# A mixture-of-experts layer: the gathered rows arrive transposed by the DMA instead of by TensorE

**Trace summary.** How to read it: one execution, slowest core, us unless ns; L and a number is a source line. 1 busy time by engine, 2 the same in 40 slices (tenths; PEclk the granted TensorE clock), 3 DMA queues, 4 the chain that set the end, 5 groups by cost and what they waited for, 6 DMA issues and landing times.

```text
span 1809.5 us, 57021 instructions
## 1 busy us (share of the span) xinstructions
PE 1629.6 (90%) x15775; PEld 1428.5 (79%) x15776; DVE 1201.1 (66%) x4195; ACT 1062.1 (59%) x2040; POOL 927.8 (51%) x827
## 2 busy tenths in 40 slices
PE   1125999999999999999999999999999999999997
PEld 0014888787888888888888887887888888889996
DVE  7986777676767677676767676676767776433332
ACT  5563666565656566565666565565656666555553
POOL 5774555455555455454555554554545554533333
PEclk9999999999999999999999999999999999999999
DMA  6552444343444434343444444343434444533232
GB/s 213 177 183 84 87 91 94 77 94 80 94 95 88 93 82 94 83 97 74 94 83 92 92 93 93 79 91 89 86 83 96 91 82 82 122 55 49 49 52 27
DMA packets 138632, 165.34 MB, mean 91 GB/s; under 512 B 15088, under 2 KB 127920, under 8 KB 138160
## 3 DMA queue, kind: packets, MB, share of 16 engines
q0 software_dynamic: 51168, 70.16, 22.7%
q1 hardware_dynamic: 87120, 90.85, 17.4%
HBM read 71.35 MB, written 89.61 MB: 89 GB/s over the span
## 4 chain that ended last, share of the span: by engine, by line
PE 88%; DVE 6%; issue 3%; DMA 1%; POOL 0%; SPq 0%; ACT 0%; POOLq 0%; DVEq 0%; ACTq 0%
PE ps L903 40%; PE psy L1016 39%; PE ps_xt L988 3%; PE psa L903 3%; PE psa L954 2%; DMA records<-rec,dest 1%; DVE xin L887 1%; DVE xs L587 1%; DVE w_all L848 1%; DMA b_bc<-in_L_ffn_b 0%; DVE rec L715 0%; DVE s_a L688 0%; DVE rec L714 0%; DVE rec L601 0%; DVE amax L879 0%
## 5 line engine op out<-in xcount | busy, mean ns | idle before, releaser
L459 POOL DMA_INDIRECT out<-res,tok x270 | 460.0, 1704 | 738.2 <-DVE res L841 620.2
L903 PE MATMUL ps<-xt,w_all 128*128 128x256 f16 x6480 | 752.4, 278 | 10.7 <-issue 10.7
L1016 PE MATMUL psy<-w_all,hidden 128*128 x6480 | 729.6, 273 | 1.3 <-DVE res L829 1.1
L903 PEld LDWEIGHTS ps<-xt,w_all 128*128 x6480 | 639.6, 100 | 98.4 <-issue 15.8
L1016 PEld LDWEIGHTS psy<-w_all,hidden 128*128 128x128 f16 x6480 | 628.3, 98 | 80.9 <-issue 5.0
L526 ACT ACTIVATE h<-ps,b_col 128x256 f32<-128x256 f32 x1080 | 435.9, 473 | 274.8 <-PE ps L903 225.0
L859 DVE SCALAR_TENSOR_TENSOR hidden<-h,hidden 128x512 f16<-128x512 f32 x540 | 349.6, 689 | 338.5 <-ACT hidden L541 333.2
L438 POOL DMA_INDIRECT records<-rec,dest x256 | 278.8, 1089 | 86.2 <-issue 79.8
L500 ACT ACTIVATE xta<-psa 128x512 f16<-128x512 f16 x128 | 76.4, 597 | 405.5 <-PE psa L954 405.5
L541 ACT ACTIVATE hidden<-h 128x512 f16<-128x512 f32 x540 | 312.1, 637 | 0.0
L829 DVE SCALAR_TENSOR_TENSOR res<-psy,b_bc 128x512 f32<-128x512 f32 x135 | 93.4, 692 | 122.6 <-PE psy L1016 105.8
(11 more groups left out here) (127 smaller groups left out, 1042.8 us busy)
## 6 DMA issues: line engine op xcount, KB each, us to landing
rows<-records SPq DMA_DIRECT2D x135, 265.0 KB, 3.1
xin<-in_x SPq DMA_DIRECT2D x64, 256.0 KB, 3.5
hidden<-in_L_ffn_W SPq DMA_DIRECT2D x32, 512.0 KB, 4.4
out<-xin SPq DMA_DIRECT2D x128, 128.0 KB, 2.9
out<-res,tok POOLq DMA_INDIRECT x270, 3.9
records<-rec,dest POOLq DMA_INDIRECT x256, 3.3
records<-pad_rec SPq DMA_DIRECT2D x18, 132.5 KB, 7.8
b_bc<-in_L_ffn_b SPq DMA_DIRECT2D x1, 1024.0 KB, 6.7
```

What stands on the lines that cost most here:

```text
L459: pool.indirect_dma_start(out=out, out_offset=bass.IndirectOffsetOnAxis(ap=tok[:, st.slot(off, 8), h:h + 1], axis=0), in_=res[:, slot, h, ...
L903: ins = pe.matmul(psum, a, b, start=n == 0, stop=n == len(parts) - 1)
L1016: ins = pe.matmul(psy[:, h, :], hidden[:, slot, k, c * SLOTS + h * P:c * SLOTS + (h + 1) * P], w, start=c == 0 and n == 0 and h == 0, stop ...
```

**Timings so far.**

| | before |
|---|---|
| time, median of 3 (us) | 1812.0 (1811.21 to 1813.76) |
| profiled execution: its own time / its span (us) | 1811.55 / 1809.5 |
| TensorE matmul busy | 1629.6 us, 90% |
| TensorE weight load busy | 1428.5 us, 79% |
| VectorE / ScalarE / GpSimd busy | 66% / 59% / 51% |
| DMA, mean | 91 GB/s |
| chain that ended last | PE 88%, DVE 6%, issue 3%, DMA 1% |

**Task.**

```python
A = einsum('od,bdn->bon', adj, layernorm(x))            # graph stage
x = x + max(relu(A[:, :, None, :] + (C - A)[..., None]), axis=-1)   # C = A + b
xf = layernorm(x).reshape(16384, 256)                   # expert stage
probs = softmax(xf @ Wr + br); topk_p, topk_i = top_k(probs, 2)
# each expert has 5120 places, given in the order of the tokens; weights renormalised
expert_in = rows of xf, sorted by expert                # (8, 5120, 256)
h = gelu(expert_in @ W1 + b1)                           # 256 -> 1024
y = h @ W2 + b2                                         # 1024 -> 256
out = x + sum over the 2 experts of weight * y[place of the token]
```

**Patch.** SyncE starts two DMAs for an expert tile instead of one. The first transposes while it transfers: 256 rows of 512 two-byte numbers go to 128 partitions x 4 blocks x 256 columns of `xt`, which now has four buffers. The second takes the last 18 numbers of each row (weights and token number) to `meta`. TensorE's eight transposes and ScalarE's copy are gone; the up projection waits for the first DMA. SyncE now waits, before it refills a buffer, for the down projection of the tile four before. The PSUM bank that is free now takes the transposes of the token tiles, so the wait for the row maximum stands later, and the two expert numbers are read at the head of the step.

```diff
--- before.py
+++ after.py
@@ -130,8 +130,8 @@
         hidden = sb("hidden", [P, 2, 2, FC * SLOTS], F16)
         stage = hidden[:].bitcast(F32).rearrange("p a b c -> p (a b) c")
         h32 = sb("h32", [P, 2, 2 * SLOTS], F32)
-        rows = sb("rows", [P, 2, 2, ROW], U16)
-        xt = sb("xt", [P, 2, 2, 2 * SLOTS], F16)
+        meta = sb("meta", [P, 4, 2, ROW - COL_W], U16)
+        xt = sb("xt", [P, 4, 4, SLOTS], F16)
         tok = sb("tok", [P, 8, 2], I32)
         wsel = sb("wsel", [P, 4, 2], F32)
         zero_rows = sb("zero_rows", [P, D], F32)
@@ -189,9 +189,8 @@
         ps1 = [ctx.enter_context(nc.psum_tensor(f"ps1_{k}", [P, 2 * SLOTS], F32)) for k in range(4)]
 
         psy = ctx.enter_context(nc.psum_tensor("psy", [P, 2, D], F32))
-        ps_xt = ctx.enter_context(nc.psum_tensor("ps_xt", [P, 2, 2 * SLOTS], F16))
+        ps_xta = ctx.enter_context(nc.psum_tensor("ps_xta", [P, 4 * P], F16))[:]
         psa = ctx.enter_context(nc.psum_tensor("psa", [P, 512], F32))
-        ps_xta = psa[:, 0:2 * P].bitcast(F16)
         ps_lg = psa[:, 0:2 * E]
         ps_gnn = psa[:, 2 * P:2 * P + D]
         pss = ctx.enter_context(nc.psum_tensor("pss", [P, 512], F32))
@@ -203,7 +202,8 @@
         const_in = sem("const_in")
         x_in = [sem(f"x_in{k}") for k in range(4)]
         w_in = [sem(f"w_in{k}") for k in range(4)]
-        rows_in = [sem(f"rows_in{k}") for k in range(2)]
+        meta_in = [sem(f"meta_in{k}") for k in range(4)]
+        xt_in = [sem(f"xt_in{k}") for k in range(4)]
 
         init_out = [sem(f"init_out{k}") for k in range(4)]
         scattered = [sem(f"scattered{k}") for k in range(8)]
@@ -252,8 +252,6 @@
         tab_sem = sem("tab_sem")
 
         meta_done = sem("meta_done")
-        xt_psum = sem("xt_psum")
-        xt_done = sem("xt_done")
         h_psum = sem("h_psum")
         gelu_done = sem("gelu_done")
         h_hi = sem("h_hi")
@@ -356,14 +354,17 @@
                             for k in range(GROUP):
                                 sp.wait_ge(scattered[st.slot(off - 2 * GROUP, 8) + k],
                                            st.val(off - 2 * GROUP, 8, 32, 32))
-                    if st.later(off, 2):
-
-                        sp.wait_ge(xt_psum, st.val(off, plus=-1))
-                        sp.wait_ge(meta_done, st.val(off, plus=-1))
+                    if st.later(off, 4):
+
+                        sp.wait_ge(y_psum, st.val(off, plus=-3))
+                        sp.wait_ge(meta_done, st.val(off, plus=-3))
                     q = sp.value_load(table(rowtile_t, st, off), min_val=0, max_val=EMPTY_TILE)
+                    slot = st.slot(off, 4)
+                    src = records.bitcast(F16).rearrange("(n t) c -> n t c", t=SLOTS)[bass.DynSlice(q, 1)]
+                    sp.dma_start_transpose(xt[:, slot], src.rearrange("n t c -> (n t) c")[:, 0:2 * D]).then_inc(xt_in[slot], 16)
                     src = records.rearrange("(n h p) c -> n p h c", h=2, p=P)[bass.DynSlice(q, 1)]
-                    slot = st.slot(off, 2)
-                    sp.dma_start(rows[:, slot], src.rearrange("n p h c -> p (n h) c")).then_inc(rows_in[slot], 16)
+                    src = src.rearrange("n p h c -> p (n h) c")[:, :, COL_W:ROW]
+                    sp.dma_start(meta[:, slot], src).then_inc(meta_in[slot], 16)
 
                 if st.i % 2 == 0 and st.at(-4, GRAPHS):
                     if st.later(4, 0):
@@ -549,14 +550,6 @@
                     gelu(3)
                     hi(2)
                     hi(3)
-
-                off = LAG - 1
-                if st.at(off, NF):
-                    act.wait_ge(xt_psum, st.val(off, plus=1))
-                    if st.later(off, 2):
-
-                        act.wait_ge(h_psum, st.val(off, 1, FC, -FC))
-                    act.activation(xt[:, st.slot(off, 2)], ps_xt[:], ACT.Copy).then_inc(xt_done, 1)
 
             steps(act, body)
 
@@ -863,15 +856,15 @@
 
                 off = LAG - 1
                 if st.at(off, NF):
-                    slot = st.slot(off, 2)
+                    slot = st.slot(off, 4)
                     if st.slot(off, 4) == 0:
                         wait_alone(dve, list_done, min_list(st, off))
                     e = load_expert(dve, st, off)
-                    dve.wait_ge(rows_in[slot], st.val(off, 2, 16, 16))
+                    dve.wait_ge(meta_in[slot], st.val(off, 4, 16, 16))
                     dve.tensor_copy(tok[:, st.slot(off, 8), :][:, :, None],
-                                    rows[:, slot, :, COL_TOK:ROW].bitcast(I32))
+                                    meta[:, slot, :, COL_TOK - COL_W:ROW - COL_W].bitcast(I32))
                     dve.tensor_copy(wsel[:, st.slot(off, 4), :][:, :, None],
-                                    rows[:, slot, :, COL_W:COL_TOK].bitcast(F32)[:, :, bass.DynSlice(e, 1)]
+                                    meta[:, slot, :, 0:COL_TOK - COL_W].bitcast(F32)[:, :, bass.DynSlice(e, 1)]
                                     ).then_inc(meta_done, 1)
 
                 if st.at(0, GRAPHS):
@@ -946,10 +939,15 @@
 
             def body(st):
 
+                if st.at(LAG, NF):
+                    if st.slot(LAG, 4) == 0:
+                        pe.wait_ge(list_done, min_list(st, LAG))
+                    e_up = load_expert(pe, st, LAG)
+                if st.at(LAG + 1, NF):
+                    e_down = load_expert(pe, st, LAG + 1)
+
                 if st.at(0, GRAPHS):
                     pe.wait_ge(rec_done, st.val(0, plus=1))
-                    if st.later(0, 1):
-                        pe.wait_ge(amax_done, st.val(0))
                     for c in range(4):
                         ins = pe.transpose(ps_xta[:, c * P:(c + 1) * P], rec[:, st.slot(0, 8), c * P:(c + 1) * P].bitcast(F16),
                                            ident[:])
@@ -957,42 +955,30 @@
 
                 off = LAG
                 if st.at(off, NF):
-                    slot = st.slot(off, 2)
-                    if st.slot(off, 4) == 0:
-                        pe.wait_ge(list_done, min_list(st, off))
+                    slot = st.slot(off, 4)
                     if st.reg is None and st.first == off:
                         pe.wait_ge(w_hi, 4 * E)
                         pe.wait_ge(w_lo_pool, len(lo_by_pool))
                         pe.wait_ge(w_lo_dve, 4 * E - len(lo_by_pool))
-                    e = load_expert(pe, st, off)
-                    pe.wait_ge(xt_done, st.val(off, plus=1))
+                    pe.wait_ge(xt_in[slot], st.val(off, 4, 16, 16))
                     for c in range(FC):
                         if c % 2 == 0 and st.later(off, 1):
                             pe.wait_ge(gelu_done, st.val(off, 1, FC, c + 2 - FC))
                         parts = []
                         for dc in range(DC):
-                            xh, xl = (xt[:, slot, k, dc * SLOTS:(dc + 1) * SLOTS] for k in range(2))
-                            wh, wl = (w_cols[:, bass.DynSlice(e * (4 * DC * DFF) + (k * DC * DFF + dc * DFF + c * P), P)]
+                            xh, xl = (xt[:, slot, 2 * k + dc, :] for k in range(2))
+                            wh, wl = (w_cols[:, bass.DynSlice(e_up * (4 * DC * DFF) + (k * DC * DFF + dc * DFF + c * P), P)]
                                       for k in range(2))
                             parts += [(wh, xh), (wh, xl), (wl, xh)]
                         products(ps1[c // 2][:, c % 2 * SLOTS:(c % 2 + 1) * SLOTS], parts).then_inc(h_psum, 1)
 
-                off = LAG - 1
-                if st.at(off, NF):
-                    slot = st.slot(off, 2)
-                    pe.wait_ge(rows_in[slot], st.val(off, 2, 16, 16))
-                    if st.later(off, 1):
-                        pe.wait_ge(xt_done, st.val(off))
-                    for h in range(2):
-                        for c in range(4):
-                            ins = pe.transpose(ps_xt[:, c // 2, (c % 2 * 2 + h) * P:(c % 2 * 2 + h + 1) * P],
-                                               rows[:, slot, h, c * P:(c + 1) * P].bitcast(F16), ident[:])
-                    ins.then_inc(xt_psum, 1)
                 routing(st)
 
 
                 if st.at(0, GRAPHS):
                     pe.wait_ge(xta_done, st.val(0, plus=1))
+                    if st.later(0, 1):
+                        pe.wait_ge(amax_done, st.val(0))
                     slot = st.slot(0, 8)
                     products(ps_lg,
                              [(xta[:, st.slot(0, 2), c * P:(c + 1) * P], wr16[:, c % 2, :]) for c in range(4)])
@@ -1003,13 +989,12 @@
                 off = LAG + 1
                 if st.at(off, NF):
                     slot = st.slot(off, 2)
-                    e = load_expert(pe, st, off)
                     if st.later(off, 1):
                         pe.wait_ge(y_read, st.val(off))
                     for c in range(FC):
                         if c % 2 == 0:
                             pe.wait_ge(h_done, st.val(off, 1, FC // 2, c // 2 + 1))
```

(2 more changed lines are left out.)

**Outcome.** Change in run time: -3.7%.

| | before | after |
|---|---|---|
| time, median (us) | 1811.93 | 1745.31 (1744.42 to 1748.44) |
| ratio | | 0.9634, 95% interval 0.9617 to 0.9651 |
| profiled execution: span (us) | 1809.5 | 1746.7 |
| TensorE matmul busy | 1629.6 us | 1563.7 us |
| ScalarE busy | 1062.1 us | 938.3 us |

What follows compares the result with a forecast made beforehand. The prediction took TensorE's stream as the bound, busy 386.39 of 400 us mid-kernel. From 1812 us it took 61 for transposes and 2 for side edits, and added some 6 for late loads: 1755 us, range 1738 to 1850.

Steps and rivals of the forecast that it cites:

- 61 us for this term: TensorE's chain: eight row transposes of 0.45 us leave it for each of 135 tiles, 61 us less.
- ScalarE's copy was worth nothing, as forecast: ScalarE, beside the chain: the copy of 1037 ns a tile, 140.0 us in all, goes and buys nothing itself.
- 4 to 8 us for the new pair of loads: Expert tile loads: landing goes from 3.1 to 4-8 us, DMA share 0.41 to perhaps 0.7, hidden by two steps' lead.
- The forecast's way to the slower side: Transposing load at 12.4 us a tile or more; DMA limits at about 13 us a step, some 1930 us; slower: chance 0.27.
- the step of the forecast that failed: Later row-maximum wait and earlier expert-number reads shorten only TensorE's idle pieces, 13.6 us in 400: 2 us gained.
- The 6 us back for late loads at the start and the drain: Start and drain of the kernel: late loads give back some 6 us of the gain.

**Why the prediction was nearly right, and which of its terms were off.**

**The main cause.** The kernel went from 1811.9 to 1745.3 us because eight row transposes for each of 135 expert tiles left TensorE's stream, which sets the pace. They take 0.45 us a tile, 60.8 us in all. Leaving only them out of the kernel before, with the plain load and ScalarE's copy in place, gave 1750.4 us, 64 us less. Putting eight such transposes back into the changed kernel gave 1799.7 us, 54 us more. Neither figure is the transposes alone: in the first the loop lost 7 us more than they are long, since the clock stayed up at its head, in the second the idle pieces got shorter by 7.5. The forecast was 61 us for this term and 1755 us for the whole, in a range of 1738 to 1850 us. The whole gain has two parts: with the transposing load but without the two side edits (the later wait for the row maximum and the earlier reads of the expert numbers) the kernel took 1760.1 us, 50 us less than before, and the side edits together brought the other 17 (by the ratios; 15 by the times).

**ScalarE's copy was worth nothing, as forecast.** The changed kernel with a copy of the same size on ScalarE took 1742.1 us, no more than without it.

**The transposing load was costed too high.** The forecast estimated 4 to 8 us for the new pair of loads and a DMA share of 0.7. The load of 256 rows of 1 KB landed in 3.1 us (median), like the plain one, and the share went from 0.41 to 0.47 in the middle of the kernel, though the packets doubled from 138632 to 281177. It was issued 18 to 30 us ahead of the product that reads it in the loop, and 8.9 us ahead for the first tile, and nothing waited for it. The forecast's way to the slower side took 12.4 us a tile for this load; nothing of it was there. Its price did not follow from its terms either: 12.4 us and 5 us of other traffic make 17.4 us a step, not the 13 from which the forecast had 1930 us. The Trainium skill, DMA: Bandwidth & Descriptors, section Latency and other measured facts, gives 261 GB/s for DMA transposes with a non-contiguous middle dimension. By that figure 262144 bytes are an estimated 1.0 us of transfer. The trace's 3.1 us to landing is no test of it, since a load of 8 KB in the same trace took 2.4 us to land.

**The side edits were mis-sized: the step of the forecast that failed.** It gave them 2 us, on the ground that they can shorten only TensorE's idle pieces in the long middle. Without both edits the changed kernel took 1760.1 us (ratio to the kernel before 0.9726), with both 1745.3 (0.9634): 0.0092 x 1812 = 17 us. The four combinations:

| | reads ahead of each projection | reads at the head of the step |
|---|---|---|
| wait at the head of the step | 1760.1 us (0.9726) | 1745.2 us (0.9621) |
| wait behind the up projection | 1736.9 us (0.9578) | 1745.3 us (0.9634) |

So their effects don't add: by the ratios the wait alone moved is worth 27 us, the reads alone moved 19 us, and both 17. Between the profiled executions, from which the next figures are, both are worth 11 us. Two things lie behind it, and both edits together gained only by the first.

The first is the fill of the pipeline. The transposes of the 25th token tile began at 227.3 us in the profile with neither edit and at 216.1 us with both, 11.2 us sooner. With the reads early and the wait in its old place they began at 225.3 us: it is the later wait that lets TensorE run ahead there. In the old place that wait stopped TensorE for 80.6 us in the first 260, in the new one for 17.5, while other waits grew.

The second is the old order of the pair inside the loop. The read stands behind the wait in TensorE's order. When VectorE's signal came less than some 0.9 us before the down projection ran out, TensorE stood idle ahead of the next up projection, for 0.58 us in a step where the signal was 0.15 us ahead. The kernel before had 2.9 us of such gaps in the 96 steps of the loop, since its step was 0.45 us longer and the signal mostly came in time; the changed kernel without the side edits had 9.2 us. Either edit alone removes them, and the loop is then 11 to 14.5 us shorter. That the gap is the read of the expert number, laid open by the wait ahead of it, is the reading that fits all four combinations; the read itself is in no trace. With both edits the gaps are gone too, but the idle pieces at the head of the loop grew, and the loop took 1158.2 us against 1157.0 with neither.

**The 6 us back for late loads at the start and the drain were too many.** Without the side edits the first 24 steps and the part behind the loop became 14.8 us shorter, and they hold 17.6 us of transposes, so at most 2.8 us came back. With the side edits the first 24 steps alone became 12.5 us shorter, 3.2 of them by transposes.

**Something was given back at the head of the loop.** The loop's 96 steps hold 43.2 us of transposes and lost only 35.7. At each turn TensorE stood idle 4.46 us instead of 3.46 (44.6 and 34.6 us in ten turns). With the reads alone put back there were 35.5 us in ten turns, and the kernel took 1736.9 us, 8 us less than the change as made (10 by the ratios). With the wait alone put back there were 35.9 us. So neither edit lengthens the turn by itself; the two together do. Why they do, and what the remaining 3.5 us a turn consist of, no run took apart: the trace calls them "issue", no semaphore ends them, and they are there only where the loop goes round.

**The sum as it came out**, in the spans of the profile: 60.8 us of transposes, 9.3 us more in the fill, less 7.5 us given back in the loop, makes 62.6 of the 62.8 us. The 9.3 and the 7.5 are what is left of their parts when the transposes are taken off. The forecast had 57 us: it took 6 us off for late loads and added 2 for the side edits where 9 went away in the fill, and it had no 7.5 us given back in the loop. That it came within 10 us of 1745 is in part luck, since the two terms that it missed have opposite signs. By the medians the gain is 66.6 us, 4 more than between the two profiled executions, mostly because the profiled execution of the changed kernel was the slowest of its four (1748.4 us).

**What to carry to other kernels.**

Where one engine is busy 386 of 400 us, cost a change by what leaves that engine's stream, in the durations of its own chain, and take work of other engines beside it (here 140 us of copies) as nothing until a wait shows otherwise. A transposing load issued two steps ahead was a good place here for transposes that TensorE would make. Then look at each wait that stands just ahead of a register read: when the pacing engine gets faster, its signal can come late more often. Here it paid to put the wait later or the read ahead of it; try the two apart, since both together were 8 to 10 us worse than the better one alone. And look at the fill of the pipeline by itself: the side edits gained there, not in the middle where the forecast looked for them.

**What the runs showed of the hardware.**

- A DMA that transposes 256 rows of 512 two-byte numbers into 128 partitions landed in 3.1 us at the median (3.0 to 4.7), beside other traffic with a DMA share of about 0.4; SyncE spent 1.27 us on its issue (median of 135), against 0.38 us for the plain load of the same rows.
- TensorE's clock fell at the head of the loop in all 11 turns of the kernel before: over 20 us around one of them the granted clock was 0.91, and at the start of the up projection there 0.50, the lower of the two levels (1.2 GHz instead of 2.4). That projection, after 3.00 us of idle time, took 6.99 us. Without the row transposes the idle piece of such a turn was 2.21 us, the clock stayed at 1.00 and the projection took 5.41 us, 1.6 us less; the clock fell in only 2 of its 11 turns, and the loop's up projections took 12 us less on the chain. The Trainium skill, TensorE: Matmul & The Clock Gate, section Loop structure matters more than you think, says that the loop nest decides whether the matmuls keep the full clock. In the loop of the kernel before the clock fell nowhere but at the turn, which agrees; but the two kernels have the same loop nest, and one kept its clock in 9 turns of 11. The length of the idle piece does not decide it alone: one of 2.35 us was followed by a projection of 6.75 us, and one of 2.33 us in the other kernel by one of 5.41. The runs do not tell what does, nor why that kernel's pieces were shorter.
- A wait that is over before TensorE runs dry can still go with idle time behind it, where a register read follows it: 0.58 us where the signal came 0.15 us ahead of TensorE's next instruction, at most 0.2 us where it came 0.9 us ahead, and none from 1.0 us on. With the read ahead of the wait there was none.
